# Five cross-attention pairs with keys made early instead of four, and their attended rows in PSUM banks of their own

**Profiler page.** How to read it: one execution, slowest core, us unless ns; L and a number is a source line. 1 busy time by engine, 2 the same in 40 slices (tenths; PEclk the granted TensorE clock), 3 DMA queues, 4 the chain that set the end, 5 groups by cost and what they waited for, 6 DMA issues and landing times.

```text
span 1231.9 us, 18504 instructions
## 1 busy us (share of the span) xinstructions
PE 1157.8 (94%) x6428; PEld 1003.8 (81%) x6428; DVE 823.0 (67%) x1876; ACT 470.6 (38%) x1109; POOL 319.3 (26%) x189
## 2 busy tenths in 40 slices
PE   8989979887888899999999999999999997999998
PEld 7768868777777788988888898888889886788886
DVE  4865787667676666665666666566666677777775
ACT  4642244343333434343334434333443433422221
POOL 3340223131213133231313323131332311122221
PEclk9999999999899899999999999999999999999999
DMA  8330112121212011110101111010111001222221
GB/s 306 118 119 24 35 29 88 39 69 38 77 38 68 21 52 42 52 51 21 51 21 51 42 51 51 21 51 21 51 42 51 26 26 52 103 102 79 78 100 68
DMA packets 25849, 74.74 MB, mean 61 GB/s; under 512 B 3792, under 2 KB 5840, under 8 KB 25696
## 3 DMA queue, kind: packets, MB, share of 16 engines
q1 hardware_dynamic: 25616, 74.38, 18.4%
q10 hardware_dynamic: 208, 0.04, 0.0%
HBM read 68.12 MB, written 6.29 MB: 60 GB/s over the span
## 4 chain that ended last, share of the span: by engine, by line
PE 83%; DVE 9%; ACT 4%; issue 3%; POOL 1%; DVEq 0%; POOLq 0%
PE psum L1169 24%; PE psum L1171 23%; PE psum L1170 23%; PE psum L1367 3%; DVE R L754 3%; ACT R L529 3%; PE psum L1368 3%; PE psum L1321 2%; PE psum L1322 2%; PE psum L1310 2%; DVE RAW L1001 2%; DVE xT_lo L754 1%; PE psum L1193 1%; PE psum L1186 1%; DVE X L935 1%
## 5 line engine op out<-in xcount | busy, mean ns | idle before, releaser
L754 DVE TENSOR_TENSOR R<-psum,R 128x512 fp32r<-128x512 f32 (+1 forms) x249 | 165.0, 686 | 159.5 <-ACT R L529 159.1
L475 POOL TENSOR_TENSOR R<-RAW,R 128x1024 fp32r<-128x1024 f32 x64 | 154.8, 2419 | 408.7 <-ACT R L529 408.7
L529 ACT ACTIVATE R<-psum 128x512 fp32r<-128x512 f32 (+1 forms) x249 | 141.1, 597 | 270.9 <-PE psum L1171 251.4
L529 ACT ACTIVATE R<-RAW 128x1024 fp32r<-128x1024 f32 (+2 forms) x189 | 147.2, 792 | 252.6 <-DVE RAW L1001 153.7
L1169 PE MATMUL psum<-xT_hi,R 128*128 128x512 f32 x432 | 169.0, 391 | 5.0 <-DVE xT_lo L754 5.0
L1170 PE MATMUL psum<-xT_lo,R 128*128 128x512 f32 x432 | 168.7, 390 | 0.0
L1171 PE MATMUL psum<-xT_hi,R 128*128 128x512 f32 x432 | 168.4, 390 | 0.0
L1169 PE MATMUL psum<-R 128*128 128x512 f32 x384 | 154.1, 401 | 7.3 <-DVE R L754 3.1
L1170 PE MATMUL psum<-R 128*128 128x512 f32 x384 | 152.0, 396 | 0.0
L1171 PE MATMUL psum<-R 128*128 128x512 f32 x384 | 152.0, 396 | 0.0
L1169 PE MATMUL psum<-R,cT 128*128 128x256 f32 x512 | 147.7, 289 | 2.3 <-POOL R L475 2.3
(11 more groups left out here) (130 smaller groups left out, 2239.4 us busy)
## 6 DMA issues: line engine op xcount, KB each, us to landing
RAW<-in_weights SPq DMA_DIRECT2D x64, 512.0 KB, 4.2
RAW<-in_words SPq DMA_DIRECT2D x11, 773.0 KB, 4.3
RAW<-in_scales SPq DMA_DIRECT2D x11, 768.0 KB, 5.7
k_early<-kst SPq DMA_DIRECT2D x16, 256.0 KB, 2.1
kst<-k_early SPq DMA_DIRECT2D x16, 256.0 KB, 2.7
kraw<-in_weights SPq DMA_DIRECT2D x8, 256.0 KB, 5.6
RAW<-in_ctxT SPq DMA_DIRECT2D x4, 512.0 KB, 6.8
RAW<-in_ctx SPq DMA_DIRECT2D x1, 2048.0 KB, 15.9
```

Source lines behind the costliest of these rows:

```text
L475: pool.tensor_tensor(w_lo[k], RAW1[:, k * BLK:(k + 1) * BLK], w_hi[k].bitcast(F32), ALU.subtract).then_inc(w_ready[k], 1)
L529: return act.activation(o, i, ACT.Copy, **k)
L754: return dve.tensor_tensor(o, a, b.bitcast(F32), ALU.subtract)
```

**Starting point.**

- median of 3 runs: 1235.17 us (1229.79 to 1235.47)
- the profiled execution: time, span: 1234.02 us, 1231.9 us
- PE busy: 1157.8 us (94%)
- DVE busy: 823.0 us (67%)
- ACT busy: 470.6 us (38%)
- POOL busy: 319.3 us (26%)
- mean granted PE clock: 0.985
- chain that ended last: PE 83%, DVE 9%, ACT 4%, issue 3%

**Reference program.**

```python
x = x + jnp.tanh(g_xattn[0]) * _L0_xattn_ref(ctx, ctx, _layernorm(x))       # small attention: SIM, softmax, CONTEXT
x = x + jnp.tanh(g_ffn[0])   * _L0_ffn_ref(_layernorm(x), A_w, B_w, Wq_w, keys)   # router, 64 experts of rank 8
x = x + jnp.tanh(g_xattn[1]) * _L1_xattn_ref(_layernorm(x), ctx, mask, position_bias, ln_weight, w_q, w_k, w_v, w_out)
x = x + jnp.tanh(g_ffn[1])   * _L1_ffn_ref(_layernorm(x), w1, s1, w2, s2, w3, s3)     # int4 weights, hidden 1376
# _L1_xattn_ref: 32 heads of 128
h_q = rmsnorm(x) @ w_q.T ; h_k = ctx @ w_k.T ; h_v = ctx @ w_v.T
score = softmax(h_q @ h_k.T + position_bias, masked) ; out = (score @ h_v) @ w_out.T
# x and ctx: (8, 128, 512) float32
```

**Modification.** There are five light pairs instead of four. In a light pair the attended rows go to banks 1 and 2 (`av`; bank 1 holds no keys there), their sum goes to `kraw` (`asum`) instead of `E`, and the order in a unit is scores, attend, maxima, attended sum, output addition. Key tiles 18 and 19 are made in unit 1 of pair 0. The other new steps go into the stages, some between the transposes of LN1 and LN2. Half of x is loaded ahead of the transposed context; the first four key tiles are no longer made in one block ahead of LN1, and there are 26 warming transposes in place of 44.

```diff
-WARM_START = 44
+WARM_START = 26
-EARLY = 4
+EARLY = 5
 EARLY_TILES = 4 * EARLY
 EARLY_FIRST = 4
-EARLY_STEPS = {(LN1_T, 1): 4, (CONTEXT, 0): 6, (CONTEXT, 1): 4, (LN2_T, 0): 11, (ROUTE, 0): 5, (LN2_T, 1): 2,
-               (ROUTE, 1): 3, (EXPERTS, 0): 6, (EXPERTS, 1): 7}
+EARLY_LAST = EARLY_TILES - 2
+EARLY_STEPS = {(LN1_T, 1): 2, (SIM, 1): 3, (CONTEXT, 0): 7, (CONTEXT, 1): 4, (LN2_T, 0): 11, (ROUTE, 0): 5, (LN2_T, 1): 2,
+               (ROUTE, 1): 4, (EXPERTS, 0): 4, (EXPERTS, 1): 5}
+TILE_STEPS = {LN1_T: 1, LN2_T: 1}
...
+        av = psum[:, 1:3, :].rearrange("p k (a w) -> p (k a) w", a=2)
+        asum = kraw[:, 0, :].rearrange("p (b q) -> p b q", b=HB)
...
         def early_bank(n):
+            if n >= EARLY_LAST:
+                return (5, 1)[n - EARLY_LAST]
             return (0, 1, 6, 7)[n] if n < EARLY_FIRST else n % 2
...  SP
             early_weights(0)
+            x_part(0)
+            x_part(1)
             ctxT_part(0)
             early_weights(1)
             ctxT_part(1)
-            x_part(0)
-            x_part(1)
             ctxT_part(2)
             ctxT_part(3)
...
                 if keys_before:
                     early_keys(n - 1, 2)
+                elif keys:
+                    spill(EARLY_LAST)
+                    spill(EARLY_LAST + 1)
                 weight_block(QK1, n)
...  ACT, start
+            ctxT_hi(0)
             act.wait_ge(ld_small, 48)
             act.activation(gate[:], par[:], ACT.Tanh).then_inc(gates_ready, 1)
+            normalise(1, 0)
+            ctxT_hi(1)
             act.wait_ge(filled, 1)
             copy(g_hi, PS[bank(0)][:, 0:DC * NE].rearrange("p (c e) -> p c e", c=DC)).then_inc(hi0, 1)
-            for c in range(DC):
-                ctxT_hi(c)
-            normalise(1, 0)
-            early_out(0)
-            early_out(1)
+            ctxT_hi(2)
+            ctxT_hi(3)
...  ACT, pairs
-                    if u > 0 or not first:
+                    if not early and (u > 0 or not first):
                         attended(i, u)
...
                     exped.then_inc(exp_s, 1)
+                    if first and u == 1:
+                        early_out(EARLY_LAST + 1)
+                    if early:
+                        attended(i, u, asum)
...  DVE, pairs
-                    if u > 0 or not first:
+                    if not early and (u > 0 or not first):
                         attended(i, u)
...
-                    for k in outs[0:1]:
+                    for k in () if early else outs[0:1]:
                         add_out(i, k, first)
                     maxima(u)
+                    if early:
+                        attended_sum(i, u, asum, av)
+                        for k in outs[0:1]:
+                            add_out(i, k, first)
...
                     normed(u)
+                    if early:
+                        attended_lo(i, u, asum)
...  PE, stages
-            for c in range(DC):
-                for n in range(EARLY_FIRST):
-                    early_step(n, c)
+            for n in range(EARLY_FIRST):
+                early_step(n, 0)
+            route_keys()
+            for n in range(EARLY_FIRST):
+                early_step(n, 1)
...
             for stage, h in ORDER:
+                if (stage, h) == (LN1_T, 1):
+                    for n in range(EARLY_FIRST):
+                        early_step(n, 3)
...
+                    if b > HB * h and (stage, h) != (LN1_T, 0):
+                        early_steps(TILE_STEPS.get(stage, 0))
                     if stage == LN1_T:
                         pe.wait_ge(xn_ready, b + 1)
                         transpose_tile(f, b)
+                        if h == 0:
+                            early_step(b, 2)
...  PE, pairs
                     pe.wait_ge(k_lo_s, i * 4 + (u + 1))
-                    if u > 0 or not first:
+                    if early:
+                        pe.wait_ge(max_s, i * 16 + 4 * u)
+                    elif u > 0 or not first:
                         pe.wait_ge(pv_summed, i * 4 + u)
...
                     if u in V_FILLS:
                         value(V_FILLS[u][eighth // 4], eighth % 4)
+                    elif first and u == 1:
+                        early_steps(1)
...
                     project(u, 0)
+                    if early:
+                        pe.wait_ge(pv_summed, i * 4 + u - 1)
+                    elif u == 0 and not first:
+                        pe.wait_ge(pv_summed, i * 4 - 1)
                     if u > 0 or not first:
                         transpose_p(i, u)
+                    if first and u == 2:
+                        pe.wait_ge(kst_ready, EARLY_TILES)
...
                         row_fills(u, eighth)
+                    scores(u)
                     if early:
-                        attend(i, u)
-                    scores(u)
+                        attend(i, u, halves=av)
                     for eighth in range(cut_at, 8):
                         row_fills(u, eighth)
```

More of the change, by code:

```diff
@@ L278, in bank @@
         def bank(g):
+            if g == 0:
+                return 5
             if g < grp(LN3_T, 0):
@@ L339, in _ @@
             sp.dma_start(RAW1[:, :], ab).then_inc(ld_ab, 16)
+            early_weights(4)
             spill(2)
             spill(3)
-            early_weights(4)
             early_weights(5)
@@ L345, in _ @@
             spill(5)
+            early_weights(6)
             sp.wait_ge(const_lo_v, DC + 2)
@@ L351, in _ @@
             spill(6)
-            early_weights(6)
+            spill(7)
             early_weights(7)
-            for n in range(7, 12):
-                spill(n)
+            spill(8)
+            spill(9)
+            early_weights(8)
+            spill(10)
+            spill(11)
+            early_weights(9)
+            spill(12)
+            spill(13)
             sp.wait_ge(const_lo, 2 + DC)
@@ L359, in _ @@
                              weights[0, :, k * BLK:(k + 1) * BLK]).then_inc(ld_w[k], 16)
-            for n in range(12, EARLY_TILES):
+            for n in range(14, EARLY_LAST):
                 spill(n)
@@ L450, in _ @@
             early_split(0)
+            half_root(1, 0)
             early_split(1)
-            half_root(1, 0)
             early_split(2)
@@ L455, in _ @@
             early_split(3)
-            const_lows(DC, (2, 3), lambda c: c_hi[:, 2 * c:2 * c + 2, :], lambda c: c_lo[:, 2 * c:2 * c + 2, :],
+            const_lows(DC - 2, (2, 3), lambda c: c_hi[:, 2 * c:2 * c + 2, :], lambda c: c_lo[:, 2 * c:2 * c + 2, :],
                        lambda c: rawC[:, 2 * c:2 * c + 2, :])
@@ L471, in _ @@
             ab_lows((3,))
+            early_split(8)
+            early_split(9)
             def weight_lo(k, n):
@@ L554, in early_out @@
                 copy(kst[:, n % 2, :], PS[early_bank(n)]).then_inc(kst_ready, 1)
+            ctxT_hi(0)
             act.wait_ge(ld_small, 48)
             act.activation(gate[:], par[:], ACT.Tanh).then_inc(gates_ready, 1)
+            normalise(1, 0)
+            ctxT_hi(1)
             act.wait_ge(filled, 1)
             copy(g_hi, PS[bank(0)][:, 0:DC * NE].rearrange("p (c e) -> p c e", c=DC)).then_inc(hi0, 1)
-            for c in range(DC):
-                ctxT_hi(c)
-            normalise(1, 0)
-            early_out(0)
-            early_out(1)
+            ctxT_hi(2)
+            ctxT_hi(3)
             for b in range(HB):
                 hi_T(grp(LN1_T, b), b, xT_hi)
-            early_out(2)
-            early_out(3)
+            for n in range(EARLY_FIRST):
+                early_out(n)
             normalise(1, 1)
+            early_out(4)
             for b in range(HB, B):
                 hi_T(grp(LN1_T, b), b, xT_hi)
+            early_out(5)
             def ctx_hi(c):
@@ L586, in probs0 @@
                     copy(p_hi[:, b, :], e0[:, b, :], scale=rsum[:, b:b + 1]).then_inc(p_hi0, 1)
-            ctx_hi(0)
-            ctx_hi(1)
-            early_out(4)
+            for c in (2, 3, 0, 1):
+                ctx_hi(c)
             exps0(0)
-            ctx_hi(2)
-            ctx_hi(3)
             probs0(0)
-            early_out(5)
+            early_out(6)
             exps0(1)
             probs0(1)
-            early_out(6)
+            early_out(7)
             act.wait_ge(ld_ab, 16)
@@ L601, in _ @@
                 copy(ab_part(0)(c), RAW1[:, c * 1024:(c + 1) * 1024]).then_inc(const_hi, 1)
-                if c in (1, 3):
-                    early_out(7 + c // 2)
+                if c in (0, 2):
+                    early_out(8 + c // 2)
             normalise(2, 0)
-            early_out(9)
+            early_out(10)
             for b in range(HB):
                 hi_T(grp(LN2_T, b), b, xT_hi)
+            early_out(11)
             normalise(2, 1)
-            early_out(10)
-            early_out(11)
+            early_out(12)
+            early_out(13)
             for b in range(HB, B):
                 hi_T(grp(LN2_T, b), b, xT_hi)
-            early_out(12)
```

(65 more changed lines are left out.)

**Effect.** Run time went up by 1.5%.

| | before | changed |
|---|---|---|
| median, runs beside each other | 1232.55 us | 1252.24 us (1250.69 to 1252.66) |
| ratio | | 1.0147, 95% interval 1.0106 to 1.0187 |
| profiled execution: time, span | 1234.02, 1231.9 us | 1250.69, 1248.5 us |
| PE, DVE, ACT, POOL busy | 1157.8, 823.0, 470.6, 319.3 us | 1167.8, 838.9, 470.2, 327.3 us |
| mean granted PE clock | 0.985 | 0.975 |

Windows of the kernel before, cut at the first scores of pair 0, of pair 1, of pair 6 and of pair 15; the five stretches are the stages, pair 0, pairs 1 to 5, the normal pairs 6 to 14, and pair 15 with the last sublayer. By these cuts the four light pairs of the kernel before end at 440 us. Columns: stretch and length, busy us of PE, PEld (weight loads), DVE, ACT and POOL with instructions, granted clock, DMA share, GB/s.

What follows compares the result with a forecast made beforehand. Normal pairs were taken as PE-bound, light pairs as held by PE waits and a lower clock. Plus 3 us for five light pairs and plus or minus 0 to 1 ahead of pair 1 gave 1237 us, range 1218 to 1246.

Steps and rivals of the forecast that it cites:

- the wait of the scores only changes its cause: Light units: the scores also need the low part of the keys, so they start only about 1.2 us earlier.
- the wait for the first output addition: Units 1 and 3 of a light pair: PE's fourth output tile waits 1.2 us for the moved addition, twice a pair.
- five light pairs take about 5 x 57 = 285 us: Pairs 1 to 5: five light pairs take about 285 us, where four and a normal one take about 282: plus 3.
- 0.4 us longer: Light pair at equal clock: the banks' gain set against the moved addition's waits leaves it about 0.4 us longer.
- near 0.91 to 0.97 again: PE clock in the light pairs, expected at this level because PE stays as idle as before.
- 2.4 us a pair for the addition: Cost in a light pair of moving the first output addition: PE waits 1.2 us, twice a pair.
- 2.0 us a pair for the banks: Light-pair gain from own banks: 0.2 us in three units, 1.4 us in the one without a weight block.
- most fits into the waits for the layer norms: Ahead of pair 1: 16 added steps, 10.9 us, mostly fit there and in unit 1 of pair 0; PE idles 22.9 us.
- The first softmax wait: In the stages ahead of pair 0: loading x earlier takes perhaps 2 us off this wait.

**Why the prediction was wrong.**

The time was said to be 1237 us, about no change, in 1218 to 1246 us. It was 1252.24 us.

**The main cause of the loss.** There are two parts of about the same size. First, the change moves DVE's first output addition of a light unit behind the maxima and the attended sum, and PE waits for it nearly twice a pair (9 times in five pairs), 0.9 us each: with the addition alone put back the changed kernel took 1237.89 us, 14.4 us less. Second, a light pair, in which no keys are projected, takes longer in this kernel than a normal one, 55 to 59 us against 53.9 us, and the change makes one more of them, with 16 key steps (10.9 us of PE work) and a new start of the kernel ahead of pair 1: the changed kernel with the old form of the light pair (attended rows in the banks of the scores, attend ahead of the scores, the addition at its old place) took 1248.61 us, 13.4 us more than the kernel before. Against both stands what banks of their own for the attended rows and the new order win with the addition at its old place, 10.7 us: the difference of these two runs.

**Why a light pair wins nothing.** One DVE operation, the low part of the loaded keys, has two SBUF inputs and takes 2.4 us or more in 15 of 20 units of the changed kernel, where POOL subtracts a weight block at the same moment; alone it takes 0.68 us. PE waits 2.7 us for it in three units of four. With ACT splitting the keys ahead of the weight block that operation took 0.7 us, the light pairs of the changed kernel 47.8 us in place of 57.6 us, and the whole kernel 1198.15 us, 54 us less and 3% below the kernel before. On the SBUF of the chip, the Trainium skill, "SBUF — State Buffer", section "Who interferes with whom", says that a DVE instruction with two SBUF inputs contends with a GpSimd instruction that reads SBUF, and that the order of issue decides who blocks. The trace agrees: issued 0.5 us behind POOL, DVE ended 0.55 us after it; issued ahead, it took its 0.68 us.

**How the loss divides.** The new form alone in the kernel before: +4.3 us. All but the form: +13.4 us. Of this the new start alone (fewer warming transposes, x loaded earlier, the first key tiles made around the LN1 transposes) is 3.7 us; the rest, about 10 us by difference of runs, belongs to the fifth light pair and its key steps. The trace of the changed kernel with the old form, against the one before, divides it so: stages +5.7, pair 0 +0.3, light pairs 1 to 4 +1.3, the fifth light pair in place of a normal one +3.9, pair 15 and the last sublayer +2.7.

**Right: the wait of the scores only changes its cause.** The forecast was that the scores would wait for the keys instead of the attended sum, and start little earlier. The trace shows waits of 2.70 us for the keys, where they were 2.80 us for the sum. That the wait for the first output addition would come on top was right too; it was put at 1.2 us and measured 0.89 us.

**The step that failed first: "five light pairs take about 5 x 57 = 285 us".** They took 290.6 us. Part of the miss is in the sum itself: the forecast had worked out a pair as 0.4 us longer than the 57.0 us that one took before, which gives 287 us, and then left the 0.4 us out. The rest is the clock. Taking off half of the time that the clock records show at the lower level (1.2 of 2.4 GHz), a light pair is 53.1 us before and 54.0 us after, an estimate of +0.9 us where +0.4 us was said. But the clock was taken as given, "near 0.91 to 0.97 again", and a wait of 0.9 us as costing 0.9 us. With the output addition put back the light pairs lost 8.5 us of waits and 16.7 us of time, as their mean clock rose from 0.93 to 0.95. In these two traces a repeated wait of PE was charged about twice; as the executions with the addition put back spread by 21 us, longer where their clock was lower, the factor is rough. Both terms that the forecast cancelled against each other, 2.4 us a pair for the addition and 2.0 us a pair for the banks, cost and won more than that: 3.3 us and 2.6 us in the light pairs of the traces, 2.9 us and 2.1 us by a fifth of the medians' differences. At full clock they are an estimated 2.0 us (54.0 us with the addition moved, 52.1 us with it put back) and 0.9 us (52.9 us in the old form). So the term of the banks was put too high, that of the addition about right, and what was missing is the clock on top.

**The second: "most fits into the waits for the layer norms".** The 16 key steps ahead of pair 1 were to cost nothing or 1 us, together with the new start; that stretch grew by 3.4 us (212.15 to 215.52 us). Half of the steps are in the stages ahead of pair 0. There PE was idle 12.2 us before and 13.3 us after (length less busy time): as a whole the idle time took in none of them. The two waits of the second layer norm did shrink, from 4.5 to 0.7 us, but others came up: 1.2 us more behind the warming, 1.5 us around the LN1 transposes, and 2.75 us ahead of the first scores of the small attention. The first softmax wait, from which the earlier x was to take 2 us, is 1.94 us in both. The stages grew by 4.2 us in these two traces, and by about 6 us over all traces: 151.5 to 154.2 us in three with the old stages, 158.1 to 161.1 us in four with the new ones. The 8 steps in unit 1 of pair 0 mostly went into idle time: that pair became 0.8 us shorter, or 0.2 us longer with the attend matmuls that have left it, and its idle time fell from 10.7 to 6.3 us.

**The third, not foreseen at all: pair 15 and the last sublayer, +4.3 us.** The program there is the same and PE's idle time no longer (14.6 us before, 13.6 us after), but the clock was 0.97 in place of 1.00. In the traces of the other runs the same stretch took 253.2 to 256.9 us, and the length went with the time at the lower clock (0.2 us in the shortest, 15.9 us in the longest). Why the same waits bring the clock down in some executions and not in others is open; it was not tested.

**What to carry to other kernels.**

Taking matmuls out of a loop in which PE waits for something else may shorten nothing; before more such iterations are made, compare the light and the normal iteration in the windows, and find what ends the wait behind the one that the trace names, here a DVE operation of 0.7 us that took 2.4 us. Where an operation takes a multiple of its usual time only while another engine runs, try another order of issue. A short wait repeated in every iteration is to be priced with the clock that it may take away. And when a change has a gain and a cost in it, build each alone: here 10.7 us were won and 14.4 us lost by two parts of one new form, and together they looked like nothing.

**What was not expected of the hardware.**

The exchange of two ACT copies was worth 54 us in the changed kernel and 24.5 us in the kernel before. In both, the mean clock of the light pairs went from 0.93 to 1.00. In the five light pairs of the changed kernel PE's idle time fell from 47.5 to 16.0 us: 31.5 us less of waiting came with 48.7 us less of time, as 41.0 us at the lower clock went to nothing. Where DVE was first by 0.2 us, it kept its 0.68 us and POOL took 2.73 us instead of 2.4 us, so here the one that came second paid:

```profile
261.67 0.68 DVE L781 TENSOR_TENSOR R<-kst,R 128x512 fp32r<-128x512 f32 x1
...
261.87 2.73 POOL L495 TENSOR_TENSOR R<-RAW,R 128x1024 fp32r<-128x1024 f32 x1 [1.49 <-ACT R L549]
```
